# A two-layer relational graph convolution on one core: four banks for sums and counts, one-hots two octs ahead, the transform half a block later

### What does this kernel compute?

```python
def _rgcn_layer(x, src, dst, edge_type, w_rel, root, bias):
    N = x.shape[0]
    seg = dst * NUM_REL + edge_type
    xs = x[src]
    sums = jax.ops.segment_sum(xs, seg, num_segments=N * NUM_REL)
    cnt = jax.ops.segment_sum(jnp.ones(seg.shape, x.dtype), seg, num_segments=N * NUM_REL)
    mean = (sums / jnp.maximum(cnt, 1.0)[:, None]).reshape(N, NUM_REL, -1)
    return jnp.einsum('nrd,rdo->no', mean, w_rel) + x @ root + bias
...
edge_type = jnp.argmax(msg[:, NODE_EMB_DIM:-NODE_EMB_DIM], axis=1).astype(jnp.int32)
h = jax.nn.relu(_rgcn_layer(x, src, dst, edge_type, w_rel1, root1, b1))
return _rgcn_layer(h, src, dst, edge_type, w_rel2, root2, b2)
...
x = _layernorm(x + _L0_gnn_ref(...), axis=-1)
```

### What does the change do?

The two banks of sums become four (two octs in flight), the counts move into free columns of those banks (the window shrinks from 51 to 44 nodes to make room), and the banks ps_cnt and ps_iota go. S, hit and hit_typ get seven slots and are made two octs ahead, without a wait; make_S reads the numbers 0 to 139 from the SBUF tile iota_c. Types are turned a block further ahead, the transposed x shares a bank with the products, counts are turned beside the sums, and the transform of a block comes between the two octs of a step, half a block later than before; what follows it (ACT's take-out, DVE's reduction, the stores) moves back likewise.

```diff
-QWIN = 51
+QWIN = 44
 QCOL = QWIN * R
+CCOL = QCOL
+RCOL = CCOL + 4 * TWIN
...
-        S = sb("S", [P, 2, GT, TCOL])
-        hit = sb("hit", [P, 2, GT, TWIN], BF16)
-        hit_typ = sb("hit_typ", [P, 2, GT, 32], BF16)
+        S = sb("S", [P, PER, GT, TCOL])
+        hit = sb("hit", [P, PER, GT, TWIN], BF16)
+        hit_typ = sb("hit_typ", [P, PER, GT, 32], BF16)
...
-        ps_agg = [ps(f"ps_agg{q}") for q in range(2)]
+        ps_agg = [ps(f"ps_agg{q}") for q in range(4)]
         ps_y = [ps(f"ps_y{k}") for k in range(3)]
-        ps_iota = ps("ps_iota")
-        ps_cnt = ps("ps_cnt")
         ps_misc = ps("ps_misc")
...
# ScalarE, the steps of a pass
+                            next_indices(l, i, 2 * k, last)
+                            if not (first and k < 3):
+                                finish(l, s - 3)
+                            next_indices(l, i, 2 * k + 1, last)
                             if not (first and k < 2):
+                                take_block(l, s - 2, (k - 2) % PER)
+                    finish(l, NBLOCK - 3)
+                    for b in (NBLOCK - 2, NBLOCK - 1):
+                        take_block(l, b, b % PER)
+                        finish(l, b)
...
# TensorE
+                    for h in range(2):
+                        bank = ps_agg[o % 2 * 2 + h]
                         pe.wait_ge(agg_taken, g * 2 + (h + 1))
-                        t_.matmul(ps_agg[h][:, 0:QCOL], lhsT=zero_b[:, 0:P], rhs=zero_b[:, 0:QCOL],
+                        if l == 0:
+                            if h == 0:
+                                pe.wait_ge(hit_ready, g + 1)
+                            count(bank, o % PER, h)
+                            if h == 0 and rc is not None:
+                                pe.wait_ge(agg_taken, rc[1] + 4)
+                                turn_counts(bank, RCOL, rc[0])
+                        t_.matmul(bank[:, 0:QCOL], lhsT=zero_b[:, 0:P], rhs=zero_b[:, 0:QCOL],
                                   start=True, stop=False)
...
+                            off = offsets(i * (2 * PER) + 2 * k)
+                            aggregate(l, i, 2 * k, off, last, ((k - 2) % PER, s * 4 - 2) if behind else None)
+                            if behind:
+                                transform(l, s - 2, (k - 2) % PER, s * 4 - 2,
+                                          (i if k > 0 else i - 1) * 16 + (l * LAPS * 16 + 16))
+                            off = offsets(i * (2 * PER) + 2 * k + 1)
+                            aggregate(l, i, 2 * k + 1, off, last)
...
# VectorE
-            link(v_.tensor_copy(ps_iota[:, 0:TCOL], iota_c[:, :]))
...
-                def make_S(l, g, sl):
-                    if not (l == 0 and isinstance(g, int) and g < 2):
-                        dve.wait_ge(agg_ready, g * 2 + (l * QUADS - 2))
-                    v_.tensor_tensor(S[:, sl, :, :], bc1(ps_iota[:, 0:TCOL], GT, TCOL),
+                def make_S(g, sl):
+                    v_.tensor_tensor(S[:, sl, :, :], bc1(iota_c[:, :], GT, TCOL),
                                      bc(comb_t[:, bass.ds(g * GT, GT)], GT, TCOL), ALU.is_equal).then_inc(S_ready, 1)
...
+                def add_counts(q, bank, h, pos, off):
+                    dve.wait_ge(cnt_step, q)
+                    for c in range(4):
+                        win = cnt_ring[32 * c:32 * c + R, bass.ds(pos[h] + off[4 * h + c], TWIN)]
+                        at = CCOL + c * TWIN
+                        ins = v_.tensor_tensor(win, bank[32 * c:32 * c + R, at:at + TWIN], win, ALU.add)
+                    ins.then_inc(cnt_step, 1)
+
+                def take_counts(b, k, turned):
+
+                    v_.tensor_scalar(rc_t[:, :], turned, 1.0, None, ALU.max).then_inc(rc_step, 1)
+                    v_.memset(cnt_ring[:, k * P:(k + 1) * P], 0.0)
+                    dve.wait_ge(rc_step, b * 3 + 1)
+                    v_.reciprocal(rc_t[:, :], rc_t[:, :]).then_inc(rc_step, 1)
+                    dve.wait_ge(rc_step, b * 3 + 2)
+                    dve.sem_inc(held, 1)
+                    v_.tensor_copy(rc_all[:, bass.ds(b * R, R)], rc_t[:, :]).then_inc(rc_step, 1)
+
+                def add_oct(l, i, o, behind, k):
+                    g = i * (2 * PER) + o
+                    pos = places(g)
+                    off = tile_places(g) if l == 0 else None
                     for h in range(2):
+                        q = g * 2 + h
+                        bank = ps_agg[o % 2 * 2 + h]
+                        dve.wait_ge(agg_taken, q + (l * QUADS + 4))
+                        dve.wait_ge(agg_ready, q + (l * QUADS + 1))
+                        if l == 0:
+                            add_counts(q, bank, h, pos, off)
+                            if h == 0 and behind is not None:
+                                take_counts(behind, (k - 2) % PER, bank[:, RCOL:RCOL + R])
                         win = ring[:, :, bass.ds(pos[h], QWIN)]
+                        v_.tensor_tensor(win, bank[:, 0:QCOL].rearrange("p (n r) -> p r n", r=R), win, ALU.add
                                          ).then_inc(agg_taken, 1)
...
# VectorE, one step
+                            if l == 0:
+                                dve.wait_ge(typ_taken, s + 2 if not (last and k == PER - 1) else NBLOCK)
+                                if not (last and k >= PER - 2):
+                                    take_types(s + 2)
                             for h in range(2):
                                 o = 2 * k + h
+                                g = i * (2 * PER) + o + 2
+                                if not (last and k == PER - 1):
                                     if l == 0:
+                                        make_hits(g, (o + 2) % PER)
+                                    make_S(g, (o + 2) % PER)
                                 elif l == 0:
+                                    make_S(h, h)
                                 if h == 0:
                                     dve.wait_ge(ring_zeroed, s + (l * NBLOCK + 1))
+                                add_oct(l, i, o, s - 2 if h == 0 and not (first and k < 2) else None, k)
                                 if h == 0:
+                                    if not (first and k < 2):
+                                        give_reciprocals(l, s - 2)
+                                    if l == 0 and not (last and k >= PER - 3):
...
+                                        make_types(s + 3, None, ahead, (i + full) * 16 + (32 if tail else 16))
+                                    if not (first and k < 3):
+                                        add_up(l, s - 3)
+                            if l == 1 and not (first and k < 3):
+                                normalise(s - 3)
```

More of the change, by code:

```diff
@@ L1146, in gnn_kernel @@
         hit_ready = sem("hit_ready")
-        cnt_ready = sem("cnt_ready")
-        cnt_half = sem("cnt_half")
-        cnt_taken = sem("cnt_taken")
+        cnt_step = sem("cnt_step")
         S_ready = sem("S_ready")
@@ L1174, in gnn_kernel @@
         NCONST = 10
-        branch_sems = [attr_used, typ_step, typ_ready, typ_turned, typ_taken, idx_ready, hit_ready, cnt_ready,
-                       cnt_half, cnt_taken, S_ready, agg_ready, agg_taken, fold_read, fold_done, xt_ready, xt_taken, rc_turned,
+        branch_sems = [attr_used, typ_step, typ_ready, typ_turned, typ_taken, idx_ready, hit_ready, cnt_step, S_ready, agg_ready, agg_taken, fold_read, fold_done, xt_ready, xt_taken, rc_turned,
                        rc_step, rc_done, y_ready, y_taken, ring_zeroed, red_done, relu_done, h_saved, resid_in,
@@ L1194, in gnn_kernel @@
         eps = sb("eps", [P, 1])
-        step_row = sb("step_row", [1, NBLOCK])
-        lap_row = sb("lap_row", [1, QUADS])
+        S = sb("S", [P, PER, GT, TCOL])
+        spare = S[:, :, :, :].rearrange("p a j c -> p (a j c)")
+        at = 2 * GT * TCOL
+        first_t, last_t, row_u = (spare[0:1, at + n * TPAD:at + (n + 1) * TPAD] for n in range(3))
+        lap_row = spare[0:1, at + 3 * TPAD:at + 3 * TPAD + QUADS]
+        step_row = spare[0:1, at + 3 * TPAD + QUADS:at + 3 * TPAD + QUADS + NBLOCK]
         iota_r = iota_c[:, 0:R]
@@ L1207, in gnn_kernel @@
         comb_t = sb("comb_t", [P, TPAD])
-        first_t = sb("first_t", [1, TPAD])
-        last_t = sb("last_t", [1, TPAD])
-        row_u = sb("row_u", [1, TPAD])
         off_i = sb("off_i", [1, TPAD], I32)
@@ L1235, in gnn_kernel @@
         rc_s = sb("rc_s", [P, R])
+        rc_t = sb("rc_t", [P, R])
         rc_all = sb("rc_all", [P, NBLOCK * R])
@@ L1384, in _, with x_turned @@
             with sp.If(fast > 0):
+                def x_turned(l, b):
+                    if isinstance(b, int) and b == 0:
+                        sp.wait_ge(xt_ready, l + 1)
+                    else:
+                        sp.wait_ge(y_ready, b * 3 + l * (NBLOCK * 3))
                 def save_h(b):
@@ L1397, in _ @@
                             load_attr(s + PER, k, last=isinstance(s, int) and s + PER == NBLOCK - 1)
```

(201 more changed lines are left out.)

### Where does the old version spend its time?

How to read it: one execution, slowest core, us unless ns; L and a number is a source line. 1 busy time by engine, 2 the same in 40 slices (tenths; PEclk the granted TensorE clock), 3 DMA queues, 4 the chain that set the end, 5 groups by cost and what they waited for, 6 DMA issues and landing times.

```text
span 4428.2 us, 56393 instructions
## 1 busy us (share of the span) xinstructions
PE 2319.4 (52%) x12375; PEld 2163.6 (49%) x12376; DVE 2305.6 (52%) x5160; ACT 980.6 (22%) x3133; POOL 2972.7 (67%) x3140
## 2 busy tenths in 40 slices
PE   3555555555555555555545555555554555555555
PEld 2555454455555555555544444454444444444444
DVE  7766666666666666666534444444444444443444
ACT  1222222222222222222212222222222222222222
POOL 7666666666666666666666666666666666666665
PEclk9777777777777777677767777777777777776777
DMA  5222222222222222222122222222222222222221
GB/s 113 73 69 69 68 67 67 69 68 69 68 69 68 69 68 69 69 68 58 46 55 57 57 55 56 56 56 55 55 56 55 56 56 56 55 56 55 56 56 46
DMA packets 206603, 275.41 MB, mean 62 GB/s; under 512 B 62734, under 2 KB 156430, under 8 KB 206446
## 3 DMA queue, kind: packets, MB, share of 16 engines
q0 software_dynamic: 100032, 205.07, 17.7%
q1 hardware_dynamic: 101534, 67.96, 5.5%
q10 hardware_dynamic: 4878, 0.86, 0.2%
HBM read 260.85 MB, written 12.80 MB: 62 GB/s over the span
## 4 chain that ended last, share of the span: by engine, by line
POOL 53%; issue 27%; DMA 10%; PE 7%; DVE 2%; ACT 0%; POOLq 0%; DVEq 0%; ACTq 0%; SPq 0%
POOL rows L1307 53%; DMA rows<-in_x_dram,idx_s 5%; PE ps_agg L1598 5%; DMA rows<-table,idx_s 5%; PE ps_agg L1594 2%; DVE S L1832 1%; DVE z_s L1909 1%; ACT prod L1505 0%; PE ps_y L1624 0%; DVE ring L1866 0%; DVEq L1836 0%; ACT idx_s L1464 0%; POOLq L1331 0%; DVE o_s L1924 0%; DMA nat_s<-in_src_dram 0%
## 5 line engine op out<-in xcount | busy, mean ns | idle before, releaser
L1307 POOL DMA_INDIRECT rows<-table,idx_s x1563 | 1478.3, 946 | 725.9 <-issue 482.9
L1307 POOL DMA_INDIRECT rows<-in_x_dram,idx_s x1507 | 1431.9, 950 | 677.5 <-issue 469.5
L1598 PEld LDWEIGHTS ps_agg<-S,rows 128*128 128x128 f32 x6272 | 1493.3, 313 | 77.6 <-issue 0.4
L1594 PE MATMUL ps_agg<-zero_b 128*128 128x510 bf16 x784 | 474.5, 605 | 1997.7 <-DMA rows<-in_x_dram,idx_s 867.6
L1866 DVE TENSOR_TENSOR ring<-ps_agg,ring 128x510 f32 x784 | 541.1, 690 | 1836.1 <-PE ps_agg L1598 1827.9
L1598 PE MATMUL ps_agg<-S,rows 128*128 128x140 f32 x6272 | 1496.1, 413 | 0.0
L1594 PEld LDWEIGHTS ps_agg<-zero_b 128*128 128x128 bf16 x784 | 99.5, 127 | 2066.7 <-issue 2029.1
L1464 ACT COPY idx_s<-idx_t 128x8 uint32 (+1 forms) x385 | 75.9, 197 | 2297.9 <-PE ps_agg L1598 2297.9
L1505 ACT ACTIVATE prod<-ps_y,rc_s 128x128 f32<-128x128 f32 x1960 | 528.1, 391 | 243.4 <-DVE rc_all L1891 134.8
L1909 DVE TENSOR_REDUCE z_s<-prod 128x128 f32<-128x1536 f32 (+1 forms) x196 | 554.0, 2826 | 12.4 <-ACT prod L1508 12.4
L1832 DVE TENSOR_TENSOR S<-ps_iota,comb_t 128x1120 f32<-128x1120 f32 x392 | 516.9, 1319 | 11.7 <-issue 3.0
(11 more groups left out here) (111 smaller groups left out, 885.7 us busy)
## 6 DMA issues: line engine op xcount, KB each, us to landing
attr<-in_edge_attr_dram SPq DMA_DIRECT2D x97, 336.0 KB, 3.2
rows<-table,idx_s POOLq DMA_INDIRECT x1563
rows<-in_x_dram,idx_s POOLq DMA_INDIRECT x1507
x_in<-in_x_dram SPq DMA_DIRECT2D x97, 64.0 KB, 1.8
table<-h_s SPq DMA_DIRECT2D x97, 64.0 KB
x_in<-table SPq DMA_DIRECT2D x97, 64.0 KB, 1.9
prod<-in_x_dram SPq DMA_DIRECT2D x97, 64.0 KB
out_dram<-o_s SPq DMA_DIRECT2D x97, 64.0 KB
```

Source lines behind the costliest of these rows:

```text
L1307: pool.indirect_dma_start(out=rows[:, slot, j, :], out_offset=None, in_=(x, htab)[l][:, :], in_offset=bass.IndirectOffsetOnAxis(ap=at, axi ...
L1594: t_.matmul(ps_agg[h][:, 0:QCOL], lhsT=zero_b[:, 0:P], rhs=zero_b[:, 0:QCOL], start=True, stop=False)
L1598: ins = t_.matmul(ps_agg[h][:, bass.ds(off[j] * R, TCOL)], lhsT=rows[:, o % PER, j, :], rhs=S[:, o % 2, j, :], start=False, stop=(c == 3))
```

### What were the times without the change?

| what | value |
|---|---|
| time, median of 3 runs | 4421.81 us |
| the profiled execution's own time, and its span | 4430.21 us, 4428.2 us |
| busy: POOL, PE, DVE, ACT | 2972.7, 2319.4, 2305.6, 980.6 us |
| the chain that ended last, by engine | POOL 53%, issue 27%, DMA 10%, PE 7%, DVE 2% |
| gathers (line 1307) | 3126, in the second pass 946 ns each |
| one S (line 1832) | 392, 1319 ns each |
| mean granted TensorE clock | 0.726 of full speed |

### Faster or slower?

Slower: a run takes 4.0% more time than it did.

The changed kernel takes 4600.89 us (median of 8 runs, 4588.55 to 4608.04) against 4421.8 us beside it: a ratio of 1.0404, 95% interval 1.0391 to 1.0416. The profiled execution took 4615.6 us, its span is 4613.9 us, 185.7 us longer than before.

What follows compares the result with a forecast made beforehand. GpSimd's gathers were taken to bound both passes. Held gathers were to add 170 us and the pass ends some 5 us to a kernel near 4424 us; forecast 4595 us, 8 in 10 between 4490 and 4670.

Steps and rivals of the forecast that it cites:

- What bounds the kernel: Both passes: GpSimd's gathers set the time; deeper banks, earlier one-hots and a later transform can gain next to nothing.
- How a gather is held: Beside a 1.77 us VectorE tensor_tensor with both inputs in SBUF, a gather took 2.05 us instead of 0.95.
- The doubt that S, with its broadcast operands, might not hold the gathers: S holds no gathers or always falls into GpSimd's waits; time stays near 4424 us; chance of within 0.2%: 0.08.
- The size: Both passes: 392 S, 0.6 us each, nine in ten: about 210 us, lowered to 170 us for second-pass landing waits.
- The ends of the passes: Moves at the ends of both passes, one more reduction behind the last oct: some 5 us more.

### Why was the prediction right?

The forecast was 4595 us, and the changed kernel took 4600.89 us. The main cause of the loss is one operand: S, a comparison with two inputs, had one of them in PSUM and now has both in SBUF, and such an S holds a gather of GpSimd that starts beside it until it ends. The gathers' longer durations are 173.0 of the 185.7 us by which the profiled span grew. With that operand put back to PSUM the changed kernel took 4434.81 us, 0.23% over the kernel before; with that operand alone moved to SBUF the kernel before went from 4424.14 to 4558.18 us.

- **What bounds the kernel: right.** The prediction held that GpSimd's gathers set the time of both passes and that the other engines already keep up, so that four banks, earlier one-hots and a later transform could gain next to nothing. With the operand put back and all the rest of the change kept, the time was 10.7 us above the kernel before, not below it: the new order brought no gain. TensorE's busy time fell in that run from 2319.4 to 2107.0 us, off the path.
- **How a gather is held: right.** It was read from a single place in the opening of the trace before, where a gather beside an operation of 1.77 us with two SBUF inputs took 2.05 us and one beside an S fed from PSUM 0.95 us. The doubt that S, with its broadcast operands, might not hold the gathers is answered: after the change 187 gathers started between 0.05 and 0.90 us after the start of an S, and every one ended 0.81 to 0.83 us after that S; before the change 201 started so, and none took over 0.95 us. The Trainium skill states this for the chip (SBUF — State Buffer, section "Who interferes with whom"): a VectorE instruction with two SBUF inputs contends with a GpSimd instruction that reads SBUF. The trace agrees, since with one input in PSUM the gathers kept 946 and 947 ns and with two in SBUF they took 978 and 1028 ns. Since the gather takes its row numbers from idx_s in SBUF, that is likely what is held; no run tried it apart.
- **The size: right in sum, with two errors that nearly cancel.** The prediction took one gather held for 0.6 us by each of 392 S, nine in ten of them while GpSimd was issuing, 210 us. It lowered this to 170 us because every other S of the second pass would fall into GpSimd's wait for a landing; by its own terms that is 106 us for the first pass and 64 us for the second, though every other S taken off in full would have left 53 us there. The gathers' durations gained 173.0 us: 123.1 us in the first pass with its opening, 49.9 us in the second. The counts were right: 168 of the 196 S of the first pass held a gather (one that started beside the S and lasted over 1.0 us), and 96 of the 196 of the second. The hold itself was not 0.6 us in both: it was 0.75 us on average in the first pass and 0.52 us in the second. That the sum came within 3 us is therefore in part luck. With each S in two halves the gathers gained 83.7 us instead of 173.0, as a hold that ends with its operation asks for.
- **The ends of the passes: right in kind, too small.** Some 5 us were allowed for one more reduction behind the last oct. Behind the last gather of each pass VectorE now makes four of these reductions instead of three. The wait for the first layer's output rose from 26.4 to 30.1 us, and the last gather starts 31.9 us before the end instead of 27.1 (4613.9 less 4582.04, against 4428.2 less 4401.09): 8.5 us together. With the operand put back to PSUM the same two places show 8.8 of the 10.7 us that stay; the rest was not taken apart.

### What carries over to other kernels?

Where GpSimd issues gathers on the critical path, count VectorE's two-input operations (tensor_tensor here) with both inputs in SBUF: each can hold a gather until it ends, and a gain on engines off the path doesn't pay for that. Keeping one constant input in PSUM avoided it here at the same duration of the operation (1318 ns against 1320). Where no PSUM is left, shorter operations lessen it (83.7 us lost in the gathers instead of 173.0), and so does a place in a wait that GpSimd has anyhow: 100 of the 196 S of the second pass held no gather. And a stretch of the trace before that already has the suspected form beside the critical instruction, as the opening had here, prices a change before it is made.

### What did the runs show of the hardware?

A gather from GpSimd with its row numbers in SBUF is held by a VectorE tensor_tensor with two SBUF inputs until that operation ends, and ends 0.81 to 0.83 us after it (187 of 187 gathers in the changed kernel). A gather that isn't held takes 0.947 us, so the held moment lies, as an estimate from these two numbers, some 0.13 us after the gather's start. This fits another count: 32 gathers started 1.15 us or more after the start of an S of 1.32 us, and none of them lasted over 0.952 us.

The hold nearly always ends with the single operation, even when the next one of the same form follows at once: with each S in two halves, 122 of the 128 gathers that started 0.05 to 0.50 us after the start of a first half were let go at its end, and the loss in the gathers halved (173.0 to 83.7 us). Why 6 were held on through the second half stays open.

The Trainium skill tells in SBUF — State Buffer, section "Who interferes with whom", of a probe in which tensor_copy seemed to stall a DMA and tensor_tensor did not. The gathers measured here are indirect DMAs with their row numbers in SBUF, and a tensor_tensor did hold them: 4558.18 against 4424.14 us by that operand alone; for such gathers the measurement decides.
